# Value vector's signs and mean: multiplied into the attention products in PSUM instead of into the values

### What is the reference?

```python
def ste_sign(w):                       # forward: alpha * sign(w), alpha = mean |w| of the head
    ...
xh = x.reshape(B, T, H, HD)
Q, K, V = xh * ste_sign(bv_q), xh * ste_sign(bv_k), xh * ste_sign(bv_v)
scores = einsum('bthd,bshd->bhts', Q, K) * HD ** -0.5
attn = where(causal, sigmoid(scores * 4.0), 0.0)
out = einsum('bhts,bshd->bthd', attn, V)
x = layernorm(x + out.reshape(B, T, D))
x = layernorm(x + cross_attention(x, ctx))        # keys and values from ctx, queries from x
x = layernorm(x + gated_low_rank_ffn(x))
```

### Which lines change?

GpSimd no longer makes `xv`, and the buffer goes. TensorE reads `xa` itself. VectorE multiplies both banks by `vb` in place, and then adds both to `xa`. GpSimd's wait for `vb` in batch 0 goes too.

```diff
             def av(i, h):
                 pe.wait_ge(prob_ready, i * H + h + 1)
-                pe.wait_ge(xv_made, (i * H + h) * 2 + 2)
+                pe.wait_ge(x_loaded[h], i * 16 + 16)
                 for t in range(CT_):
                     free(i, "av", h, t)
                     for s in range(t + 1):
-                        last = mm(bank("av", h, t)[:, :], prob[:, h % 2, s + t, :], xv[:, h % 2, s, :],
+                        last = mm(bank("av", h, t)[:, :], prob[:, h % 2, s + t, :], xa[:, s, h * HD:(h + 1) * HD],
                                   start=s == 0, stop=s == t)
...
-            def xv_make(i, h, tiles=range(CT_)):
-                if 0 in tiles:
-                    pool.wait_ge(x_loaded[h], i * 16 + 16)
-                    if h >= 2:
-                        pool.wait_ge(*full(i, "av", h - 2, 1))
-                cols = slice(h * HD, (h + 1) * HD)
-                for t in tiles:
-                    tt(xv[:, h % 2, t, :], xa[:, t, cols], vb[:, cols], ALU.mult).then_inc(xv_made, 1)
...
             def first():
                 for c in range(CH):
                     c_split_lo(0, c)
-                    if c == 2:
-                        pool.wait_ge(vb_ready, 1)
-                        xv_make(0, 0)
...
                 for t in tiles:
                     dve.wait_ge(*full(i, "av", h, t))
+                    v.tensor_tensor(bank("av", h, t)[:, :], bank("av", h, t)[:, :], vb[:, cols],
+                                    ALU.mult).then_inc(av_signed, 1)
+                for t in tiles:
+                    dve.wait_ge(av_signed, (i * H + h) * CT_ + t + 1)
                     v.tensor_tensor(xa[:, t, cols], xa[:, t, cols], bank("av", h, t)[:, :],
                                     ALU.add).then_inc(bank_free[bank_of("av", h, t)], 1)
```

More of the change, by code:

```diff
@@ L145, in build @@
         m_part = sb("m_part", [P, OT_, 2, T], F32R)
-        xv = sb("xv", [P, 2, CT_, HD])
         ybuf = sb("ybuf", [P, 4, T])
@@ L203, in build @@
         setup_dve = sem("setup_dve")
-        wk_ready, vb_ready, weights_ready = sem("wk_ready"), sem("vb_ready"), sem("weights_ready")
+        wk_ready, weights_ready = sem("wk_ready"), sem("weights_ready")
         raw_loaded = [sem(f"raw_loaded{k}") for k in range(2)]
@@ L222, in build @@
         ln_done = [sem(f"ln_done{k}") for k in range(3)]
-        x1_hi, x1_lo, xv_made = sem("x1_hi"), sem("x1_lo"), sem("xv_made")
+        x1_hi, x1_lo, av_signed = sem("x1_hi"), sem("x1_lo"), sem("av_signed")
         q_min, q_sub, q_exp = sem("q_min"), sem("q_sub"), sem("q_exp")
@@ L979, in linear @@
                 ahead = {10: lambda: c_split_lo(nxt, 0, [0]), 11: lambda: c_split_lo(nxt, 0, [1]),
-                         13: lambda: c_split_lo(nxt, 1, [0]), 14: lambda: c_split_lo(nxt, 1, [1]),
-                         15: lambda: xv_make(nxt, 0, [0])}
+                         13: lambda: c_split_lo(nxt, 1, [0]), 14: lambda: c_split_lo(nxt, 1, [1])}
                 for s in range(3, NT_):
@@ L993, in linear @@
                 y_root(i, 5)
-                if nxt is not None:
-                    xv_make(nxt, 0, [1])
                 y_root(i, 6)
@@ L1006, in heads @@
                     root(i - 1, 1)
-                xv_make(i, 1)
                 for c in range(1, CH):
                     ct_split_lo(i, c)
-                for h in (2, 3):
-                    xv_make(i, h)
                 if ffn:
@@ L1078, in v_bind @@
                 link(v.tensor_tensor(vb[:], tmp, vb[:], ALU.add))
-                dve.sem_inc(vb_ready, 1)
             def wk_split():
```

### Where does the old version spend its time?

How to read it: one execution, slowest core, us unless ns; L and a number is a source line. 1 busy time by engine, 2 the same in 40 slices (tenths; PEclk the granted TensorE clock), 3 DMA queues, 4 the chain that set the end, 5 groups by cost and what they waited for, 6 DMA issues and landing times.

```text
span 2536.7 us, 50331 instructions
## 1 busy us (share of the span) xinstructions
PE 2397.7 (95%) x15300; PEld 2079.9 (82%) x15300; DVE 1937.9 (76%) x4446; ACT 1493.7 (59%) x4754; POOL 1023.0 (40%) x833
## 2 busy tenths in 40 slices
PE   4999999999999999999999999999999999999995
PEld 3888888888888888888888888888788888888884
DVE  6577877878687777877878777777877778778775
ACT  2383765747557474664737657475574846647373
POOL 5162451625425253361624526154251533615241
PEclk7999999999999999999999999999999999999997
DMA  5111121202212212122111212112122121221100
GB/s 202 42 46 55 68 101 68 84 28 74 84 68 92 75 35 67 68 92 76 52 50 70 99 68 84 40 63 84 68 92 75 35 67 68 92 76 61 41 35 34
DMA packets 51404, 176.33 MB, mean 70 GB/s; under 512 B 5024, under 2 KB 5152, under 8 KB 46752
## 3 DMA queue, kind: packets, MB, share of 16 engines
q1 hardware_dynamic: 51104, 172.70, 19.4%
HBM read 139.13 MB, written 33.55 MB: 68 GB/s over the span
## 4 chain that ended last, share of the span: by engine, by line
PE 49%; issue 24%; POOL 20%; ACT 3%; DVE 2%; POOLq 1%; DMA 0%; ACTq 0%; SPq 0%; DVEq 0%
PE bank L354 9%; PE bank L356 9%; PE bank L355 9%; POOL e_buf L971 7%; PE bank L376 6%; PE bank L365 5%; POOL c_part L936 5%; POOL yr L976 3%; PE bank L398 3%; POOL c_part L960 3%; PE bank L492 2%; PE bank L446 2%; POOL xv L956 2%; ACT e_buf L690 1%; ACT c_part L744 1%
## 5 line engine op out<-in xcount | busy, mean ns | idle before, releaser
L756 ACT ACTIVATE e_buf<-bank,qmin 128x64 f32<-128x64 f32 x1024 | 310.2, 323 | 176.3 <-DVE e_buf L1289 175.1
L971 POOL TENSOR_TENSOR e_buf<-e_buf,qrden 128x512 f32<-128x512 f32 x256 | 270.1, 1055 | 255.2 <-DVE qrden L1304 249.6
L354 PE MATMUL bank<-m_part,t_part 128*128 128x256 f32 x1024 | 311.9, 305 | 38.9 <-DVE t_part L1313 38.9
L354 PE MATMUL bank<-ct_part,t_part 128*128 128x256 f32 x1024 | 308.8, 302 | 19.3 <-DVE t_part L1162 18.2
L356 PE MATMUL bank<-ct_part,t_part 128*128 128x256 f32 x1024 | 289.8, 283 | 0.0
L355 PE MATMUL bank<-ct_part,t_part 128*128 128x256 f32 x1024 | 289.7, 283 | 0.0
L355 PE MATMUL bank<-m_part,t_part 128*128 128x256 f32 x1024 | 289.2, 282 | 0.0
L356 PE MATMUL bank<-m_part,t_part 128*128 128x256 f32 x1024 | 289.2, 282 | 0.0
L1162 DVE TENSOR_TENSOR t_part<-bank,t_part 128x512 fp32r<-128x512 f32 x256 | 173.8, 690 | 132.0 <-ACT t_part L701 129.6
L966 POOL TENSOR_TENSOR rstd<-ve,minus_half 128x2 f32<-128x2 f32 x48 | 33.2, 691 | 563.2 <-DVE ve L1203 560.5
L701 ACT ACTIVATE t_part<-bank 128x512 fp32r<-128x512 f32 x256 | 149.7, 598 | 178.3 <-PE bank L356 152.2
(11 more groups left out here) (153 smaller groups left out, 7129.5 us busy)
## 6 DMA issues: line engine op xcount, KB each, us to landing
xt_buf<-in_xt SPq DMA_DIRECT2D x64, 512.0 KB, 5.8
raw<-in_ctx SPq DMA_DIRECT2D x64, 512.0 KB, 5.2
xa<-in_x SPq DMA_DIRECT2D x64, 512.0 KB, 4.9
raw<-in_ctxt SPq DMA_DIRECT2D x64, 512.0 KB, 3.3
out<-x SPq DMA_DIRECT2D x32, 1024.0 KB, 4.1
vb<-in_bv_v SPq DMA_DIRECT2D x1, 1024.0 KB, 7.4
x<-in_bt SPq DMA_DIRECT2D x1, 1024.0 KB, 9.0
x<-in_art SPq DMA_DIRECT2D x1, 544.0 KB, 8.1
```

The costliest lines, as they stand in the source:

```text
L354: mm(dst, stat(HI), mov(HI), start=first, stop=False)
L756: one = activation(e_buf[:, o + h * LD:o + (h + 1) * LD], bank("q", s)[:, h * LD:(h + 1) * LD], ACT.Exp, bias=qmin[:, s % 2, h:h + 1], sca ...
L971: tt(v, v, qrden[:, n % 2, :].unsqueeze(2).to_broadcast([P, LH, LD]), ALU.mult).then_inc(q_norm, 1)
```

### How long did it take before?

| what | value |
|---|---|
| median of 3 runs | 2537.84 us |
| profiled execution, its own time | 2538.43 us |
| its span | 2536.7 us |
| TensorE matmul busy | 2397.7 us (95%), 15300 instructions |
| VectorE busy | 1937.9 us (76%), 4446 instructions |
| ScalarE busy | 1493.7 us (59%), 4754 instructions |
| GpSimd busy | 1023.0 us (40%), 833 instructions |
| GpSimd's `xv` multiply, L956, 128x512 | 128 times, mean 1290 ns, 162.8 us in all |
| VectorE's residual add, L1187, 128x512 | 128 times, median 686 ns |

### What was predicted before the run?

The prediction took TensorE, busy 95% of the span, to bound the loop. It summed 2537.8 + 15 (loop) - 7 (start) = 2546 us, slower by 0.3%, with a range of 2534 to 2554 us.

### Did it help?

Run time stayed within half a per cent, up by 0.18%.

The changed kernel takes 2542.71 us, the median of 20 runs (2541.11 to 2545.02), against 2538.03 us for the kernel before in the same 20 rounds (2537.06 to 2539.80). The ratio is 1.0018, with a 95% interval of 1.0011 to 1.0025: slower by 4.7 us. The profiled execution took 2542.33 us, its span is 2540.6 us.

What follows compares the result with a forecast made beforehand.

Steps and rivals of the forecast that it cites:

- the two mechanisms: VectorE's added operations make TensorE wait in the loop, plus 15 us; GpSimd's shorter list at the start, minus 7 us.
- the three outcomes with a chance: Faster by over 0.2%, chance 0.13; within 0.2%, 0.27; slower by over 0.2%, 0.60.
- the first: Head 3, each iteration: VectorE's low part ends about 0.9 us later, so TensorE waits 0.6 us for it.
- The second: Head 3, each iteration: key minima late by 1.2 us delay ScalarE's exponentials and the next low part, costing another 0.4 us.
- Heads 0 to 2 absorb their multiplies: Heads 0, 1 and 2: VectorE waits over 1 us in sum shortly after the residual, which absorbs the added 1.2 us.
- GpSimd's freed time: In the loop: the 163 us that GpSimd loses are worth nothing, since TensorE has no wait for `xv`.
- head 3's term: Head 3 in the loop: TensorE's waits of 0.6 and 0.4 us, 1.0 us in each of 15 iterations, plus 15 us.
- The start's gain: At the start: 9.6 us leave GpSimd's list ahead of the late weights, partly hidden behind other loads; minus 7 us, once.
- slack: Batch 0: it has no ffn work in head 3's place and should have slack, so no loss was counted there.

### Why was the prediction right, and where its terms were off?

The forecast was 2546 us, slower by 0.3%; measured were 2542.71 us, slower by 0.18%. The direction and the two mechanisms were right, their sizes were not, and one term was missing. Part of the fit is luck: the start gained 3.3 us less than forecast, and a last part that wasn't in the sum gained 3.2. And of the three outcomes with a chance, the likeliest, slower by over 0.2%, isn't the one that came: 0.18%, with an interval of 0.11 to 0.25%, lies within 0.2%, which had 0.27.

**The main cause is VectorE's queue in head 3 of the self-attention.** With the two multiplies of head 3 given back to GpSimd, and the other six left in PSUM, the kernel took 2530.49 us, 6.8 us less than the one before. With those two alone moved to PSUM it took 2548.47 us, 11.2 us more. The forecast had said 1.0 us in each of 15 iterations, by following VectorE's list from the residual to the low part that TensorE reads next; measured were 0.83 us with head 3 alone, and the trace has a new wait of TensorE for that low part in every iteration, where the kernel before has none (0.44 us by its rows, 0.6 by the starts of the matmuls). Of the two waits that it named, the first was put at 0.6 us and took 0.6: the matmul that waits for the low part began 0.70 us later, 0.10 of which it had brought along. The second, through the key minima, ScalarE's exponentials and the next low part, was put at 0.4 us and took some 0.2.

**Heads 0 to 2 absorb their multiplies, as was said.** With all eight multiplies done by VectorE and GpSimd's kept as work that nobody uses, the 15 iterations took 2318.88 us; with only head 3's two moved, 2318.99 us. VectorE waits for TensorE or ScalarE soon after the residual in these heads, and the 1.2 us go into these waits: behind head 2's residual, in the iteration at 1027 us, they were 0.21, 0.32 and 0.93 us in the kernel before and one of 0.45 is left; behind head 3's there was one of 0.24 us to begin with.

**GpSimd's freed time was put at nothing in the loop, and was worth 0.13 us per iteration at most.** With its multiplies kept as work that nobody uses, the 15 iterations took 1.9 us longer than in the changed kernel. That is more than the 0.4 us between two executions of the kernel before, but 15 tiny instructions added ahead of the loop shortened the iterations by 0.7 to 1.15 us too, so this term isn't shown. Head 3's 0.83 less this 0.13 is the 0.69 us that an iteration lost, and 10.4 us in all, where 15 were forecast. This is the largest miss: 2.6 us of it is head 3's term, the rest this one.

**The start's gain was mis-sized: 7 us forecast, 3.7 us measured** in the profiled executions, in which the late weights landed at 47.3 us instead of 50.9. The chain through GpSimd's list, the freed buffer and the late weights was the right one. But of GpSimd's 9.6 us of wait and multiplies the forecast took off only 2.6 for other loads, and the last late weight was issued 4.0 us earlier. Each buffer is reloaded once it has been split, in 3.2 us, and the chain ran through these loads twice as soon as GpSimd was free. Its split of the last context chunk also took 4.59 us, where it had taken 2.57: it ran beside VectorE's last operation on `vb`, which took 3.25 us instead of 2.29. And VectorE's list stands close behind: in the kernel with only head 3's multiplies on GpSimd that split took 2.96 us, yet the weights were issued no earlier (37.42 us), because SyncE waited 7.6 us for VectorE's probabilities. With GpSimd's multiplies kept the lead at the start was gone: the context of head 0 in batch 0 was scaled at 68.91 us, where the changed kernel does it at 64.11 and the kernel before at 67.84. The size is uncertain by about 1 us: the last late load took between 9.4 and 10.7 us in the seven profiled executions, and both kernels that kept the whole start of the kernel before came to that scaling 1.0 us later than it.

**The last part of the program was not in the sum at all.** The profile of before holds a gap of 2 us on VectorE there, at an instruction whose input was ready, and the last part took 101.97 us; the changed kernel has no such gap and took 98.75 us. A second execution of the kernel before had the gap at the same instruction and took 100.34 us. With 15 tiny instructions put ahead, in a wait of batch 0, the gap moved and the kernel took 2535.15 us against 2538.43. So the 1.6 to 3.2 us that the changed kernel gains there most likely have to do with where its code lies, not with what it computes; no run shifted the changed kernel's own code, and what the gap is stays open.

The parts add up: minus 3.7 at the start, plus 0.5 in head 3 of batch 0, where slack had been forecast, plus 10.4 in the loop, minus 3.2 at the end, is the 3.9 us between the two profiled spans; the medians of 20 runs differ by 4.7 us.

### What carries over to other kernels?

Work moved from an idle engine to a busier one costs where the busier one has no wait left before its next result is wanted, and nothing elsewhere: here six of eight moved operations were free, and two cost 12.4 us. So it pays to choose which operations to move; moving three heads of four made the kernel faster, moving all four made it slower. When a wait is taken out of a chain that goes through a reused buffer, follow the reload and the next engine in the chain as well before the saving is counted. And where a change is worth a few tenths of a percent or less, shift the code by a few dead instructions before it is credited with the difference: here 15 of them alone were worth 0.13%.

### What did the runs show of the hardware?

VectorE can stand still for about 2 us at a fixed place of the code with its input ready: 2.01 and 1.99 us at the same instruction in two executions of the kernel before, 1.73 and 2.15 us at others when instructions were added ahead of it. The 15 instructions that moved it made the program 3.3 us faster, of which the last part, where the gap is, has 1.1 to 2.7 us, by which execution of the kernel before it is compared with. The Trainium skill, "Runtime: NRT & Kernel Launch", section "Instruction fetch mechanics", says that an engine's instruction memory is refilled in blocks of 256 instructions and that crossing a block is mostly hidden; these gaps were not hidden, but no run here shows that they are such refills.

GpSimd and VectorE took longer beside each other in batch 0: two 128x512 subtractions of GpSimd took 4.59 us beside a 128x2048 addition of VectorE, which took 3.25 us; in the kernel before, where the two didn't meet, they took 2.57 and 2.29 us.

TensorE's granted clock was 0.91 of full speed, a mean of time at 2.4 GHz and at 1.2 GHz, from 2475 to 2495 us in the kernel before, behind that gap and a wait of 1.95 us for the operation that came late. In the same stretch of its second execution, with the same gap, it was 0.98, and from 2482 to 2502 us in the changed kernel, which has no gap, 0.96.
